# Linear attention inside a fused transformer block: the sum over heads on TensorE with the identity

## The chip, the cores and the metric

One Trainium2 chip, one of its cores. The metric is the time in microseconds (us) of one execution of the whole program on the device. The engines are TensorE (PE, its weight loads PEld), VectorE (DVE), ScalarE (ACT), GpSimd (POOL) and SyncE (SP); each works through its own queue in order, and they meet at semaphores.

## The reference

The input `x` is 4 x 1024 x 128 (4096 rows). It goes through half an attention and mixture-of-experts block (`f1`), a block of linear attention and an MLP, and the first kind again (`f2`):

```
x = x + 0.5 * ffn(layernorm(x))      # causal attention, H=16 heads of 8, then top-2 of 8 experts
x = x + attn(layernorm(x))           # below
x = x + 0.5 * ffn(layernorm(x))

# attn, for each row by itself (h heads, d and e within a head, HD = 8)
fq, fk = elu(q) + 1, elu(k) + 1
kv  = einsum('bhnd,bhne->bnde', fk, v)        # summed over the 16 heads
qkv = einsum('bhnd,bnde->bhne', fq, kv)
qk  = einsum('bhnd,bnd->bhn', fq, fk.sum(heads))
attn = (qkv / (qk + 1e-6)) @ wo + bo;  x = q_x + attn
out = x + gelu(ln(x) @ fc_w + fc_b) @ proj_w + proj_b
```

So the linear attention mixes heads within a row, never rows: for each of the 4096 rows, a matrix of 8 x 8 (and the sum of `fk`, the ninth column) is summed over 16 heads and applied to each head's `fq`.

## The kernel before, in words

Rows lie on the 128 partitions; a tile is 128 rows, a quad is four tiles, and there are eight quads. The first expert phase (`experts("f1")`, 597 to 1314 us of the profiled execution) does three things side by side: the expert blocks of `f1` (23 blocks of 128 gathered rows in each of four groups), the routing of later groups ("front"), and, quad by quad, everything between `f1` and `f2`, the linear attention among it.

The order is written out by hand in steps `n` of nine places `k`. In step `n` quad `n - A` (A = 2) is combined from its experts' results, normalised and projected to q, k and v; quad `n - BB` (BB = 3) goes through the sum over heads (`attend`), the output projection and the second layernorm; quad `n - C` (C = 4) through the MLP. So the attention of the eight quads is in steps 3 to 10. Every engine has the same double loop over `n` and `k` and takes its part of each. Blocks: 16 of a group's 23 come in an even step, 7 at k = 0 to 3 of the odd step after it, in steps 0 to 7. In each k TensorE does the jobs `turn` (transposing a block's rows), `up(b)`, `down(b-1)`, then the parts of quads C, BB, A, then front, then the last `down` of this k. Steps 3 and 5 also send a group's rows: GpSimd issues, after each of its four turns `t`, four indirect DMAs (`send`, L439).

The attention of one tile `t`: GpSimd writes the products `fk * v` of all heads, [H, HD, VW] with VW = 9 (the ninth column of `vx` is one), 1152 numbers a row, to `pr1` (L1433). VectorE's `attend(m, t)`, at k = t, then reduces them over the heads to `kv` (L1276), multiplies by `fq` (L1281, the weighing, with `kvt` read transposed, so with a step of VW = 9 elements), reduces over d (L1284), and divides (L1286 to L1292). GpSimd's order in a step is product 0, product 1, then for quad A the two operations `gs` (L1439, L1441, after `norm0`), product 2, product 3, then the gathers of the next quad (L1418), then a copy (L1453). `pr1` has two places, so product t waits for the sum of tile t - 2.

VectorE's order in a step, as far as it matters: k = 0 `combine` (L1266, waits for the gathered rows) and its moments, `attend` 0; k = 1 `norm0` (L404, L407; after ScalarE's root, L400), `attend` 1; k = 2 `x += gs` (L1339) and its moments, front's sum (L1248), `attend` 2; k = 3 `norm1`, `attend` 3; k = 4 `norm_twice`, and quad C's `down2` result (L1383); k = 6 and 7 `o_summed` (L1322) and q, k, v out of PSUM (L1356, L1358); k = 8 `feat` (L1369). The blocks' results (`results(b)`, L1306) come at the start and at the end of each k. VectorE reads strided out of PSUM in one place, `place_rows` (L470): 64 counts, read with a step of E = 8 elements.

PSUM has eight banks: one for `turn`, UP_PLACES = 3 for `up`, two for `down`, and two left as a ring that all other uses take in the order of a list (`ring`); a use waits until its bank's previous use has been emptied (`EMPTIED_BY`). `gelu(b)` on ScalarE waits for `down(b-2)`; `up(b)` waits for `gelu(b - UP_PLACES)`. The MLP's first product comes in four chunks (L1088, k = 0 to 2), its second is `down2` (L1095, 16 matmuls, k = 3).

## Time and profile before

| | us |
|---|---|
| three timed runs, median (lowest to highest) | 2250.32 (2243.64 to 2263.01) |
| the profiled execution, its own time | 2240.21 |
| span of the profile | 2238.5 |
| busy: PE / PEld / DVE / ACT / POOL | 1619.6 / 976.2 / 1503.1 / 1188.4 / 715.2 |
| mean granted TensorE clock | 0.829 |

The times in the profile are those of the profiled execution; 1.7 us of its time lie outside the span. "Busy" is the time in which an engine executes something; what it waited for stands in brackets in the order of time, as `[idle before <-releaser]`. A fp32 matmul appears as two records, so 16 matmuls are "x32". The clock is a share of 2.4 GHz.

### The profile page before, as it was taken

The numbers are of one execution on the slowest core, as the hardware profiler recorded it, in microseconds if no ns is written. First come the engines' busy times: TensorE is split into PE (matmuls) and PEld (weight loads), VectorE is DVE, ScalarE is ACT, GpSimd is POOL, SyncE is SP. The second block draws the span as 40 slices with busy tenths as digits, with TensorE's granted clock in tenths as the row PEclk, the third lists the DMA queues.
The fourth block names the chain that finished last, engine by engine and source line by source line (L and its number), as shares of the span: only waits on it lengthen the run. The fifth ranks groups of instructions, "written<-read, shape, count | busy, mean of one in ns | idle before, by whom it ended". The sixth has DMA issues, their size and how long they took to land. (4 is left out here: it accounts for less than half of the span.)

```text
span 2238.5 us, 36386 instructions
## 1 busy us (share of the span) xinstructions
PE 1619.6 (72%) x11170; PEld 976.2 (44%) x11170; DVE 1503.1 (67%) x4548; ACT 1188.4 (53%) x2877; POOL 715.2 (32%) x930
## 2 busy tenths in 40 slices
PE   2569999999766746757633437999999994976680
PEld 1223333333366735646522213343433333975680
DVE  5558888889241679678989827888888835253332
ACT  3147777777534534635522223777777762554350
POOL 2013222322261353353252210323232215244623
PEclk9579999999768868878766665999999975997885
DMA  3382112120057632425200013020202001966681
GB/s 79 67 193 33 35 30 38 23 36 1 1 201 245 194 117 91 153 93 166 68 19 0 0 22 54 15 44 21 45 20 45 8 1 51 360 232 200 212 290 38
DMA packets 132060, 198.31 MB, mean 89 GB/s; under 512 B 21107, under 2 KB 95901, under 8 KB 131869
## 3 DMA queue, kind: packets, MB, share of 16 engines
q1 hardware_dynamic: 91736, 164.35, 26.3%
q0 software_dynamic: 8192, 16.79, 2.3%
q10 hardware_dynamic: 31940, 14.85, 2.3%
q8 instruction: 92, 1.51, 0.3%
q14 instruction: 100, 0.81, 0.1%
HBM read 137.96 MB, written 33.31 MB: 77 GB/s over the span
## 5 line engine op out<-in xcount | busy, mean ns | idle before, releaser
L713 ACT ACTIVATE f_pt<-ps 128x512 f32<-128x512 f32 (+3 forms) x1536 | 658.7, 502 | 291.1 <-PE ps L666 283.7
L757 DVE CUSTOM_DVE_ANT_0 f_junk<-ps,sb_mask 128x256 bf16<-128x256 f32 (+3 forms) x1024 | 450.7, 485 | 134.0 <-PE ps L637 130.6
L666 PE MATMUL ps<-f_qt,f_ka 32*128 32x512 f32 (+3 forms) x1536 | 446.9, 452 | 33.8 <-ACT f_pt L713 32.0
L637 PE MATMUL ps<-f_ka,f_qs 32*128 32x512 f32 (+3 forms) x1536 | 348.9, 462 | 73.0 <-DMA f_ka<-f_raw 41.0
L680 PE MATMUL ps<-f_pt,f_va 128*9 128x512 f32 (+3 forms) x3072 | 339.6, 516 | 0.2
L763 DVE TENSOR_REDUCE f_partial<-ps 128x2 f32<-128x1024 f32 x256 | 309.3, 1219 | 26.5 <-PE ps L637 24.7
L1171 ACT ACTIVATE f_experts_h<-ps,f_experts_wb 128x128 f32<-128x128 f32 x736 | 209.5, 373 | 198.3 <-PE ps L1062 186.7
L666 PEld LDWEIGHTS ps<-f_qt,f_ka 32*128 32x128 f32 x1536 | 207.5, 189 | 226.6 <-ACT f_pt L713 189.5
L637 PEld LDWEIGHTS ps<-f_ka,f_qs 32*128 32x128 f32 x1536 | 150.8, 194 | 307.9 <-DVE f_partial L763 85.5
L1072 PE MATMUL ps<-f_experts_wb,f_experts_h 128*128 128x128 f32 x1472 | 227.6, 305 | 64.0 <-DVE f_experts_yb L1306 49.2
L816 POOL TENSOR_TENSOR sb_gate<-sb_cst 128x1 f32<-128x1 f32 x256 | 49.4, 193 | 664.9 <-ACT f_pt L713 664.9
L1072 PEld LDWEIGHTS ps<-f_experts_wb,f_experts_h 128*128 128x128 f32 x1472 | 208.2, 218 | 79.7 <-issue 57.6
L1062 PE MATMUL ps<-f_experts_xbt,f_experts_wb 128*128 128x128 f32 x1472 | 227.4, 305 | 11.0 <-DMA f_experts_wb<-weights 10.6
L1062 PEld LDWEIGHTS ps<-f_experts_xbt,f_experts_wb 128*128 128x128 f32 x1472 | 209.7, 220 | 15.8 <-DMA f_experts_wb<-weights 15.4
L1418 POOL DMA_INDIRECT f_experts_yab<-rows_out,sb_place x128 | 129.1, 1009 | 175.8 <-DMA rows_out<-f_experts_yb 127.2
L818 POOL TENSOR_SCALAR_AFFINE_SELECT f_pt<-f_pt 128x512 f32<-128x512 f32 x256 | 162.5, 635 | 35.0 <-issue 1.5
L439 POOL DMA_INDIRECT rows_in<-sb_o,sb_place x128 | 131.6, 1028 | 59.1 <-issue 35.6
L1306 DVE TENSOR_TENSOR f_experts_yb<-ps,f_experts_wb 128x128 f32<-128x128 f32 x184 | 51.6, 288 | 145.9 <-PE ps L1072 109.4
L1054 PE MATMUL ps<-sb_cst,f_experts_xb 128*128 128x128 f32 x184 | 57.9, 314 | 104.7 <-ACT f_experts_xbt L1159 59.8
L400 ACT ACTIVATE sb_sds<-sb_ves 128x4 f32<-128x4 f32 x64 | 12.3, 204 | 187.6 <-DVE sb_ves L396 187.5
L1433 POOL TENSOR_TENSOR f_experts_pr<-f_experts_feat,f_experts_vx 128x1152 f32<-128x1152 f32 x32 | 84.6, 2657 | 13.1 <-DVE f_experts_feat L1369 9.7
L1300 DVE COPY f_experts_xbt<-ps 128x128 f32<-128x128 f32 x92 | 26.6, 289 | 85.4 <-PE ps L1054 85.4
(169 smaller groups left out, 2096.4 us busy)
## 6 DMA issues: line engine op xcount, KB each, us to landing
f_experts_wb<-weights SPq DMA_DIRECT2D x184, 578.0 KB, 5.4
f_experts_xb<-rows_in SPq DMA_DIRECT2D x184, 64.0 KB, 4.4
rows_out<-f_experts_yb ACTq DMA_DIRECT2D x184, 64.0 KB
f_qs<-f_hi SPq DMA_DIRECT2D x256, 32.0 KB
f_ka<-f_hi SPq DMA_DIRECT2D x256, 32.0 KB
rows_in<-sb_mask SPq DMA_DIRECT2D x4, 1472.0 KB
f_xt<-sb_ft SPq DMA_DIRECT2D x8, 512.0 KB, 2.9
f_qs<-f_raw SPq DMA_DIRECT2D x128, 32.0 KB
```

The source lines that it names most:

```text
L439: nc.gpsimd.indirect_dma_start(rows_in[g][:, :], bass.IndirectOffsetOnAxis(ap=place[:, T, i:i + 1], axis=0), o[:, T, :], None).then_inc(s[ ...
L637: last = nc.tensor.matmul(ps[:, c0:c0 + kk1 - kk0], qs[strip(h), g, i * P:(i + 1) * P], ka[strip(h), g, kk0:kk1], start=True, stop=True)
L666: nc.tensor.matmul(bank(bank_at(it, a), width), ka[strip(h), g, j * P:(j + 1) * P], qt[strip(h), n % 2, c0:c0 + width], start=True, stop=T ...
L680: last = nc.tensor.matmul(ps[STRIP * h:STRIP * h + VW1, col:col + width], va[:, j, g * G4 + h, :], pt[:, slot(n, (half, j)), h, 0:width], ...
L713: nc.scalar.activation(pt[:, slot(n, it.x), head_of(it, a), 0:width], bank(bank_at(it, a), width), ACT.Exp, scale=SCALE).then_inc(bank_don ...
L757: last = nc.vector.tensor_tensor_reduce(junk[:, it.du % 2, a, 0:width], ps[:, at + a * BANK:at + a * BANK + width], mask[:, BANK - width:B ...
L763: nc.vector.tensor_reduce(partial[:, i - 4, x, 2 * it.y:2 * it.y + 2], both, AX.X, ALU.max).then_inc(unit_done[it.du % 2], 1)
L818: nc.gpsimd.affine_select(out=corner, in_=corner, compare_op=ALU.is_ge, fill=0.0, base=0, pattern=[[0, G4], [1, P]], channel_multiplier=-1 ...
L1062: last = nc.tensor.matmul(ps[:, col:col + ROWS], wb[:, b % W_PLACES, c * P:(c + 1) * P], xbt[:, b % T_PLACES, :], start=True, stop=True)
L1072: last = nc.tensor.matmul(ps[:, col:col + P], h1[:, b % 2, c, j * P:(j + 1) * P], wb[:, b % W_PLACES, w_at:w_at + D], start=c == 0, stop=c ...
L1171: last = nc.scalar.activation(h1[:, b % 2, c, :], ps[:, col:col + ROWS], ACT.Gelu_apprx_tanh, bias=wb[:, at, BB1_AT + c:BB1_AT + c + 1])
L1418: nc.gpsimd.indirect_dma_start(yab[:, m % 2, t, i, :], None, rows_out[g][:, :], bass.IndirectOffsetOnAxis(ap=place[:, 4 * m + t, i:i + 1], ...
```

## The change

The sum over heads leaves VectorE. TensorE multiplies the products by the identity and accumulates the 16 heads in PSUM: for tiles 0 and 1 of a quad at k = 1 (`kv0`) and for tiles 2 and 3 at k = 2 (`kv1`), 16 matmuls each with 2 x 72 columns. VectorE no longer has L1276; the weighing reads the sum from PSUM, still with a step of nine; `attend` 0 and 1 are at k = 1, 2 and 3 at k = 2. The sum over d stays. `pr1` has four places, so GpSimd's products no longer wait within a quad. In this phase UP_PLACES is two, and the ring has three banks and two more uses; in `f2` it is as before.

```diff
--- before.py
+++ after.py
@@ -337,7 +337,7 @@
         X_AHEAD = X_PLACES - 4 if ROWS == P else 2
-        UP_PLACES, DOWN_BANKS = (3, 2) if ROWS == P else (2, 1)
+        DOWN_BANKS = 2 if ROWS == P else 1
         UP_BANKS = FC * ROWS // BANK
...
@@ -916,6 +916,8 @@
             SPAN = 13 if linear else QUADS_OF * LAST
+            UP_PLACES = 3 if ROWS == P and not linear else 2
             KA = 0 if linear else 4
...
@@ -932,8 +934,9 @@
                 vx = own("vx", [P, 4, H, VW])
-                pr1, pr2 = own("pr1", [P, 2, H, HD, VW]), own("pr2", [P, H, VW, HD])
-                kv, res, den = own("kv", [P, HD, VW]), own("res", [P, H, VW]), own("den", [P, H])
+                pr1, pr2 = own("pr1", [P, 4, H, HD, VW]), own("pr2", [P, H, VW, HD])
+                res, den = own("res", [P, H, VW]), own("den", [P, H])
                 os_, ot, z2, ht = own("os", [P, 4, D]), own("ot", [P, BANK]), own("z2", [P, 4, D]), own("ht", [P, BANK])
...
@@ -978,7 +981,7 @@
             EMPTIED_BY = {"turn_x": ("xt_kept", 1, 0), "down2": ("mlp_summed", 1, 0), "turn_o": ("ot_ready", 1, 0),
-                          "prod_o": ("o_summed", 1, 0), "turn_z2": ("ht_ready", 1, 0), "turn_z": ("zt_ready", 1, 0),
+                          "prod_o": ("o_summed", 1, 0), "kv0": ("weighed", 4, 1), "kv1": ("weighed", 4, 3), "turn_z2": ("ht_ready", 1, 0), "turn_z": ("zt_ready", 1, 0),
                           "turn_f": ("otf_ready", 1, 0), "prod_f": ("f_summed", 1, 0), "turn_zf": ("htf_ready", 1, 0),
...
@@ -990,7 +993,8 @@
                         for m in quads_at(n, BB):
-                            ring += [(use, m) for use, place_ in (("turn_o", 5), ("prod_o", 6), ("turn_z2", 8)) if place_ == k]
+                            ring += [(use, m) for use, place_ in (("kv0", 1), ("kv1", 2), ("turn_o", 5), ("prod_o", 6),
+                                                                  ("turn_z2", 8)) if place_ == k]
                         for m in quads_at(n, A):
...
@@ -1100,6 +1104,16 @@
                                 for m in quads_at(n, BB):
+                                    if k in (1, 2):
+                                        i = k - 1
+                                        at = bank_of("kv" + str(i), m) * BANK
+                                        done(pe, "outer", m * 4 + 2 * i + 1)
+                                        for h in range(H):
+                                            last = nc.tensor.matmul(ps[:, at:at + 2 * HD * VW].rearrange("p (t n) -> p t n", t=2), ident,
+                                                                    pr1[:, 2 * i:2 * i + 2, h, :, :].rearrange("p t d e -> p t (d e)"),
+                                                                    start=h == 0, stop=h == H - 1)
+                                        last.then_inc(s["kv_summed"], 1)
                                     if k == 5:
...
@@ -1270,17 +1284,14 @@
                     def attend(m, t):
-                        k = m * 4 + t
-                        done(dve, "outer", k)
-                        nc.vector.tensor_reduce(kv[:, :, :].rearrange("p d e -> p (d e)"),
-                                                pr1[:, t % 2, :, :, :].rearrange("p h d e -> p (d e) h"), AX.X, ALU.add).then_inc(s["kv_summed"], 1)
-                        done(dve, "kv_summed", k)
+                        i = t // 2
+                        at = ring_bank("kv" + str(i), m) * BANK + t % 2 * HD * VW
+                        done(dve, "kv_summed", m * 2 + i)
                         fq = feat[:, t, 0:D].rearrange("p (h a d) -> p h a d", a=1, d=HD)
-                        kvt = kv[:, :, :].rearrange("p (a d) e -> p a e d", a=1)
+                        kvt = ps[:, at:at + HD * VW].rearrange("p (a d e) -> p a e d", a=1, d=HD)
                         nc.vector.tensor_tensor(pr2[:, :, :, :], fq.to_broadcast([P, H, VW, HD]), kvt.to_broadcast([P, H, VW, HD]),
                                                 ALU.mult).then_inc(s["weighed"], 1)
-                        done(dve, "weighed", k)
+                        dve.drain()
                         nc.vector.tensor_reduce(res[:, :, :], pr2[:, :, :, :], AX.X, ALU.add)
...
@@ -1389,8 +1400,9 @@
                                 for m in quads_at(n, BB):
-                                    if k < 4:
-                                        attend(m, k)
+                                    if k in (1, 2):
+                                        for t in (2 * k - 2, 2 * k - 1):
+                                            attend(m, t)
                                 for m in quads_at(n, C):
...
@@ -1427,10 +1439,10 @@
                                     done(pool, "featured", m)
-                                    done(pool, "kv_summed", m * 4 + t - 2)
+                                    done(pool, "kv_summed", (m - 1) * 2 + t // 2)
                                     fk = feat[:, t, D:2 * D].rearrange("p (h d a) -> p h d a", h=H, a=1)
                                     v = vx[:, t, :, :].rearrange("p h (a e) -> p h a e", a=1)
-                                    nc.gpsimd.tensor_tensor(pr1[:, t % 2, :, :, :], fk.to_broadcast([P, H, HD, VW]),
+                                    nc.gpsimd.tensor_tensor(pr1[:, t, :, :, :], fk.to_broadcast([P, H, HD, VW]),
                                                             v.to_broadcast([P, H, HD, VW]), ALU.mult).then_inc(s["outer"], 1)
...
```

## Rows read from the trace of the kernel before

**Rows 1.** Groups of instructions by line, whole span: products, weighing, sum over heads

```profile
L1433 POOL TENSOR_TENSOR f_experts_pr<-f_experts_feat,f_experts_vx 128x1152 f32<-128x1152 f32 x32 | 84.6, 2657 | 13.1 <-DVE f_experts_feat L1369 9.7 <-DVE f_experts_kv L1276 3.3
...
L1281 DVE TENSOR_TENSOR f_experts_pr<-f_experts_feat,f_experts_kv 128x1152 f32<-128x1152 f32 x32 | 73.7, 2304 | 1.1
...
L1276 DVE TENSOR_REDUCE f_experts_kv<-f_experts_pr 128x72 f32<-128x1152 f32 x32 | 71.0, 2219 | 2.7 <-POOL f_experts_pr L1433 2.7
```

**Rows 2.** Busy time of each engine in steps 3 to 8, clock, DMA

```profile
core 0: us, PE busy (x) PEld busy (x) DVE busy (x) ACT busy (x) POOL busy (x), PEclk, DMA share, GB/s
775.10:839.35 64.25, 33.08 (x149) 28.04 (x150) 51.65 (x100) 21.21 (x50) 36.78 (x29) 0.66 0.39 126
839.35:932.20 92.85, 60.71 (x397) 53.50 (x396) 73.24 (x210) 46.73 (x110) 33.89 (x24) 0.84 0.39 121
932.20:1000.70 68.50, 40.80 (x200) 31.51 (x199) 56.46 (x117) 31.97 (x66) 35.37 (x28) 0.71 0.34 111
1000.70:1069.30 68.60, 50.59 (x339) 44.72 (x338) 57.18 (x127) 40.71 (x100) 26.18 (x17) 0.86 0.50 157
1069.30:1130.30 61.00, 37.60 (x181) 27.33 (x179) 53.08 (x117) 29.66 (x56) 20.67 (x15) 0.74 0.15 47
1130.30:1186.90 56.60, 19.02 (x68) 13.36 (x68) 52.75 (x111) 11.04 (x18) 22.43 (x15) 0.62 0.03 10
...
```

**Rows 3.** Waits, 600 to 1320 us

```profile
DVE f_experts_acc L1266 <- DMA f_experts_yab<-rows_out,sb_place: 37.6, 4, 17.4
```

**Rows 4.** Order of time, step 8; start, length, engine, operation, idle before

```profile
1129.19 4.39 POOL L1433 TENSOR_TENSOR f_experts_pr<-f_experts_feat,f_experts_vx 128x1152 f32<-128x1152 f32 x2
...
1137.31 2.20 DVE L1276 TENSOR_REDUCE f_experts_kv<-f_experts_pr 128x72 f32<-128x1152 f32 x1
...
1143.81 0.29 DVE L1292 TENSOR_TENSOR f_experts_os<-f_experts_res,f_experts_den 128x128 f32<-128x128 f32 x1
...
1146.82 1.27 POOL L1441 TENSOR_TENSOR f_experts_gs<-f_experts_gs,sb_rows 128x512 f32<-128x512 f32 x1
...
1154.46 0.68 DVE L1339 TENSOR_TENSOR sb_x<-sb_x,f_experts_gs 128x512 f32<-128x512 f32 x1
...
1156.78 2.20 DVE L1276 TENSOR_REDUCE f_experts_kv<-f_experts_pr 128x72 f32<-128x1152 f32 x1
...
1163.70 1.11 DVE L407 TENSOR_SCALAR sb_xn<-sb_x,sb_mvs,sb_ves 128x128 f32<-128x128 f32 x4
...
1171.54 1.11 PE L323 MATMUL ps<-sb_cst,f_experts_os 128*128 128x128 f32 x4 [24.75 <-DVE f_experts_os L1292]
```

**Rows 5.** Single operations, shortest/median/longest ns, first and last start

```profile
L470 DVE TENSOR_REDUCE sb_count<-ps x8: 214/221/225, 617.0 to 2080.7; 128x8 f32<-128x64 f32 x8
...
L1284 DVE TENSOR_REDUCE f_experts_res<-f_experts_pr x32: 1352/1353/1354, 785.5 to 1272.1; 128x144 f32<-128x1152 f32 x32
...
L1322 DVE TENSOR_TENSOR sb_xn<-sb_xn,ps x8: 675/684/689, 823.4 to 1278.3; 128x512 f32<-128x512 f32 x8
```

**Rows 6.** Order of time, 16 matmuls of 128 columns, after idling and warm

```profile
1140.27 6.52 PE L1095 MATMUL ps<-sb_pj_s,f_experts_h 128*128 128x128 f32 x32 [6.90 <-ACT f_experts_h L1180]
...
1253.51 3.84 PE L1095 MATMUL ps<-sb_pj_s,f_experts_h 128*128 128x128 f32 x32 [0.78 <-ACT f_experts_h L1180]
```

**Rows 7.** Order of time, step 6

```profile
1007.73 0.17 DVE L396 TENSOR_SCALAR sb_ves<-sb_mvs 128x4 f32<-128x4 f32 x1
...
1011.14 1.92 PE L1088 MATMUL ps<-f_experts_ht,sb_fc_s 128*128 128x512 f32 x2
...
1043.09 0.29 DVE L1292 TENSOR_TENSOR f_experts_os<-f_experts_res,f_experts_den 128x128 f32<-128x128 f32 x1
...
1043.73 2.04 PE L1072 MATMUL ps<-f_experts_wb,f_experts_h 128*128 128x128 f32 x8 [4.05 <-DVE f_experts_yb L1306]
```

**Rows 8.** Order of time, step 10

```profile
1244.28 4.39 POOL L1433 TENSOR_TENSOR f_experts_pr<-f_experts_feat,f_experts_vx 128x1152 f32<-128x1152 f32 x2
...
1274.09 0.29 DVE L1292 TENSOR_TENSOR f_experts_os<-f_experts_res,f_experts_den 128x128 f32<-128x128 f32 x1
```

**Rows 9.** Order of time, GpSimd, one of the sends of step 5

```profile
952.81 0.97 POOL L439 DMA_INDIRECT rows_in<-sb_o,sb_place  x1 [0.31 <-issue]
```

## The prediction

> **What bounds the kernel now.** I read the groups of instructions by line first, then the first expert phase cut into its steps, then the waits of that stretch, and last the order in time inside single steps. The groups show that the sum over heads (L1276) costs VectorE 71.0 us in 32 reductions, the weighing (L1281) 73.7 us, and GpSimd's products (L1433) 84.6 us [rows 1]. All lie in steps 3 to 10 of the first expert phase, 775 to 1282 us; nothing else in the kernel touches them. Cut by step [rows 2], VectorE is busy 51.7 of 64.3 us in step 3, 73.2 of 92.9 in step 4, 56.5 of 68.5, 57.2 of 68.6 and 53.1 of 61.0 in steps 5 to 7, and 52.8 of 56.6 in step 8, which has no FFN blocks left (step 9 is like it). What VectorE still idles in the even steps is mostly a wait for gathered rows, 37.6 us in 4 times, one of them ahead of step 2 [rows 3]. So VectorE is the bound of the stretch, most purely in steps 8 and 9. TensorE is busy 19.0 of 56.6 us in step 8 at a granted clock of 0.62, but 60.7 of 92.9 and 50.6 of 68.6 in steps 4 and 6 at 0.84 and 0.86 [rows 2]; there it is second.
>
> **What is removed.** Per quad four reductions with their gaps go, 4 x 2.24 = 9.0 us, 32 x 2.22 = 71.0 us over the kernel. VectorE is in order and the bound, so all of it is on the path unless something else becomes late. One `attend` now takes from the start of L1276 to the end of L1292, 1137.31 to 1144.10, of which the next instruction overlaps 0.1: 6.7 us [rows 4]. Without the reduction it is 4.5 us.
>
> **What the weighing costs from PSUM.** Its second operand was `kv` in SBUF, read with a step of nine elements; it becomes PSUM, with the same step. No row shows this operation on PSUM. Nearest rows [rows 5]: L1281 takes 2.30 us on the mean for 1152 elements and the strided reduction L1276 2.22 [rows 1], while the contiguous reduction of 1152 (L1284) takes 1.353. So in SBUF the stride costs 0.87 us or a little more. L470 reduces 64 elements out of PSUM with a step of eight and takes 221 ns; from there to L1284 the slope is (1353 - 221) / 1088 = 1.04 ns an element, the contiguous rate, with no sign of a stride penalty (one of 0.75 ns an element would have shown as 48 ns). A tensor_tensor of 512 with one operand in PSUM takes 684 ns (L1322); 640 elements more at 1.04 make 1.35 us. So the weighing costs between 1.35 us (PSUM free of the penalty) and 2.2 to 2.3 us (as now). I take 1.35, because L470 is the only strided read of PSUM in the trace; an attend is then 3.6 us, and 4.5 at the other end, which is a rival below. The Trainium skill (SBUF — State Buffer, Specifications (TRN2)) says that SBUF is read in lines of 16 bytes, that each step to a new line costs, and that PSUM's lines are 8 bytes: by that rule a step of 36 bytes would be dear in both, against what L470 shows.
>
> **What is added on TensorE.** Two groups per quad, each of 16 matmuls (32 records) with 144 moving columns. The nearest row is L1095, also 16 fp32 matmuls in 32 records but with 128 columns: 3.84 us when TensorE had just been busy (1253.51), 6.52 after it had idled (1140.27) [rows 6]. Times 144/128 that is 4.3 warm and 7.3 cold. Wholly at the lower level the eight records of L1072 at 1043.73 took 2.04 us [rows 7], so 32 of them with 144 columns 9.2; ends 4.3 and 9.2. I take 4.3 where FFN blocks run and 7 where TensorE stood before. 16 groups make 69 to 147 us of TensorE time, beside VectorE's work as far as TensorE is idle.
>
> **The new wait.** Before, one product was enough for VectorE to begin. Now `attend(0)` needs products 0 and 1 and a TensorE group, and `attend(2)` needs products 2 and 3, which stand in GpSimd's queue behind the two `gs` operations, which need `norm0`. In the old order two attends covered ScalarE's square root and GpSimd's shift; now `norm0` comes at once, 6.7 us earlier, and its wait for the root is bare: I count 1.8 us from the variance to the end of `norm0`, 1.3 for the four tensor_scalar with their reciprocal (1163.70 in [rows 4] is the like) and 0.5 put in for ScalarE. Behind a waiting kv group on TensorE stand the last `down` of the same k and all later blocks; ScalarE then waits for those blocks.
>
> **Step 8 (and 9).** Products 0 and 1 end at 1133.6, the variance is ready at 1137.3 [rows 4]. kv0 runs from 1133.6 to 1138 to 1141; `norm0` ends at 1139.1; I start the attends at 1140. Two attends: 1147.2. Adding `gs` and its moments, 2.35 (1154.46 to 1156.78 [rows 4]): 1149.6. Meanwhile `gs` is ready at 1139.2 + 2 x 1.3 = 1141.8, products 2 and 3 at about 1146.8 (they took 4.39 for two undisturbed), kv1 after a pause of TensorE 7 more: 1153.8. VectorE stalls 4.2 us. Two attends 7.2 and `norm1` 1.4: 1162.4. Before, that point was 1171.5 [rows 4]. Gain 9.1 us, twice: 18. With the dear weighing 7.4 each, since the stall absorbs most of it: 15.
>
> **Step 10** has no block and no quad in front, so all four products run together from 1244.3, 2.2 each [rows 8]. kv0 can start at 1248.7 and end about 1254.5, and kv1 follows. Four attends 14.4: 1268.9, against 1274.4 [rows 8]. Gain 5.4; with the dear weighing 2.
>
> **Steps 6 and 7 (blocks).** In step 6 the variance is there at 1007.9, but the MLP chunk ahead of kv0 starts only at 1011.14, behind a transposition that waits for ScalarE, and ends at 1013.1 [rows 7]. kv0, cold, ends at 1020: VectorE, done with `norm0` at 1010, stalls 10 us, more than the first reductions cost it. Two attends, results and moments: 1030.2. kv1 comes after four half blocks (0.95 each), ScalarE's table load and gelu and a chunk, about 10 us behind kv0: 1030.6. Two attends, results, `norm1`: 1039.4, against 1043.3 [rows 7]. On VectorE's side 4.0 us; with the dear weighing 0.6. Step 7 is the same, and after k = 3 has no block, so it keeps the 4. Step 6 has ten more blocks behind it, and before it TensorE idled only 4.05 us in this region waiting for VectorE (to 1043.73 [rows 7]); the added groups use that up, so I count 1 for step 6 and, with the ranking work and `prod_f` behind kv1, 1 for step 4 (dear weighing: -1 each).
>
> **Steps 3 and 5** send rows: between product 1 and product 2, and between 2 and 3, GpSimd issues four indirect DMAs each of 1.28 us [rows 9]. Product 3 is then 2.6 + 2 x 5.1 + 2 x 2.2 = 17 us behind `norm0`, 19 with its stalls, and kv1 ends 4.3 later. In step 5 (`norm0` 940.2, worked as above) this is 963.5, attends and `norm1` 972.5 to 975 against 976.4: gain 2.5, dear 1. The sends behind product 3 move with it and are not waited for inside the step. Step 3 alike.
>
> **Costed at nothing.** The upper-projection buffer falls from three banks to two: `up(b)` then waits for gelu(b-2), but `down(b-2)`, which stands ahead of it in TensorE's queue, already waits for the same gelu. The ring grows from two banks to three, kv0 and kv1 take two more uses: kv0 and kv1 need banks that gelu chunks 0 and 2 have emptied, earlier than the products are there; `down2` now waits for the second weighing, `turn_z` for the fourth, both done before. If that cover fails, `down2` has some 10 us before L1383 needs it. `qkv1` no longer waits for `o_summed`, worth at most 1 us. Four product buffers instead of two: GpSimd waited for the old ones 3.3 us in all, in step 10, counted there. The second expert phase keeps its banks. The exit from the even steps' gather wait shifts with the results of the last block at k = 4, and so passes a gain on.
>
> **Sum.** 2.5 + 1 + 2.5 + 1 + 4 + 9.1 + 9.1 + 5.4 = 34.6 us, by the profiled execution 2240.2 - 35 = 2205. The median of the three timed runs is 10 us above that execution (2250.3, spread 2243.6 to 2263.0), and I forecast on that median: 2216.
>
> **Rivals.**
> A. The weighing stays at 2.2 us from PSUM. The same steps give 1 - 1 + 1 - 1 + 0.6 + 7.4 + 7.3 + 2 = 17 us: 2233. For it: L1276 and L1281 both pay for their stride; against it: L470. Chance 0.25. (The line rule of the Trainium skill, named above, would be its reason.)
> B. The waits take more than I allow, but TensorE still catches up: kv groups all at the lower clock (9.2), which in steps 3 to 7 moves both pairs of attends 2 to 5 us later and wipes out those gains, and halves steps 8 to 10. Gain 5 to 15: about 2240. For it: the clock of 0.62 in step 8. Chance 0.15.
> C. Slower: TensorE becomes the bound of steps 3 to 7. It is in order, kv1 stands for GpSimd's sends and shifts, and blocks queue behind it. Busy time there is 33.1 + 60.7 + 40.8 + 50.6 + 37.6 = 222.8 of 355.2 us [rows 2]. If none of its idle time can be used, ten groups add 43 us (warm) to 92 (cold); less 24 us of steps 8 to 10 that is +19 to +68: 2270 to 2318. It decides as soon as a kv group plus its wait is longer than TensorE's idle time in the step's remainder. Against it: TensorE waits for VectorE in the same steps (4.05 us before 1043.73 [rows 7]) and would wait less. Chance 0.08.
> D. The cover is better than I think: kv groups warm everywhere, and TensorE's shorter waits let blocks run earlier too. Then steps 3 to 7 give 5 each, 8 and 9 give 11, 10 gives 8: 55 us, 2195. Chance 0.07.
>
> **How the numbers follow.** The forecast has 0.45. A measurement of this kernel can tell about 1% (22 us) from no change. The forecast, D and a sliver of A lie below 2228: faster 0.58. B, most of A: within 1% 0.34. C: slower 0.08. The range reaches from D's 2195 over the forecast and A and B to 2245, leaving C and the far edge of D out.
>
> **What would show it.** No L1276 in the profile; L1281 with `ps` as input, near 1.35 or 2.2 us (separates A); kv groups of 32 records at 4.3 or above 7 us; VectorE idle before L1281 for TensorE, about 10 us in step 6, 4 in step 8; step 8 and 9 near 47.5 us, step 7 near 57, step 6 near 67; the phase ending about 35 us earlier. I am wrong if steps 3 to 7 together grow, if the kv groups wait long for banks instead of products, or if the gather waits lengthen by what VectorE saves.

## The result

The changed kernel takes 2191.27 us (median of 4 runs, 2176.12 to 2198.78) against 2250.07 for the kernel before: a ratio of 0.9723, 95% interval [0.9654, 0.9792], and 59 us in the medians. The medians here are over all runs of a kernel, while the ratios leave out the profiled execution and those in a slower state that some executions show. The forecast was 2216, a gain of 34, and its range ended at 2195, so the time lies below it. The profiled execution took 2187.69 us, with a span of 2185.9.

Where the time went is read first from the length of each step, from one first `combine` to the next, in both traces. The last column is from the `combine` of step 9 to the first load of `f2`; the phase is the whole expert phase of `f1`, from the end of its attention to that load.

| us | n = 3 | 4 | 5 | 6 | 7 | 8 | 9 and 10 | phase |
|---|---|---|---|---|---|---|---|---|
| before | 64.2 | 92.9 | 68.5 | 68.6 | 61.0 | 56.6 | 127.6 | 719.2 |
| after | 59.9 | 79.4 | 61.9 | 60.8 | 55.2 | 45.5 | 111.6 | 654.5 |
| gain | 4.4 | 13.4 | 6.6 | 7.8 | 5.8 | 11.1 | 15.9 | 64.7 |
| forecast | 2.5 | 1 | 2.5 | 1 | 4 | 9.1 | 14.5 | 34.6 |

The spans differ by only 52.6 us, because the attention of `f2`, which the change doesn't touch, took 547.2 us in this execution and 534.0 in that of before. In two more profiled executions of the changed kernel it took 534.0 and 533.9, so this 13 us is scatter; the phase was 651.2 and 650.9 there, against 654.5.

The same stretches of after by engine (columns as in [rows 2]), steps 3 to 8:

```profile
774.27:834.13 59.86, 40.37 (x214) 36.49 (x215) 35.63 (x96) 20.93 (x50) 33.98 (x29) 0.73 0.43 136
834.13:913.57 79.44, 62.47 (x468) 56.64 (x467) 59.27 (x207) 49.34 (x117) 28.18 (x21) 0.94 0.43 135
913.57:975.50 61.93, 40.11 (x250) 34.83 (x249) 40.64 (x113) 27.38 (x53) 36.02 (x31) 0.81 0.41 131
975.50:1036.32 60.82, 53.25 (x406) 48.64 (x407) 41.05 (x123) 42.69 (x108) 21.14 (x16) 0.97 0.57 177
1036.32:1091.51 55.19, 41.24 (x245) 33.26 (x244) 38.52 (x113) 28.85 (x56) 18.69 (x15) 0.83 0.18 53
1091.51:1136.98 45.47, 25.43 (x131) 19.97 (x130) 41.85 (x106) 11.32 (x18) 18.94 (x15) 0.80 0.04 12
```

Against [rows 2], VectorE lost 16 us of busy time in each of steps 3, 5 and 6 and 14 in step 4. TensorE's grew by 2.7 us in step 6, though two groups of 5.06 and 4.08 us came in; the granted clock went from 0.86 to 0.97, so the rest of TensorE's work took 6.5 us less. In step 4 the numbers are 1.8 us and 0.84 to 0.94.

The groups by line, whole span (answering to [rows 1] and [rows 5]): weighing, products, TensorE's sum.

```profile
L1292 DVE TENSOR_TENSOR f_experts_pr<-f_experts_feat,ps 128x1152 f32<-128x1152 f32 x32 | 43.2, 1350 | 60.3 <-PE ps L1113 60.2
L1445 POOL TENSOR_TENSOR f_experts_pr<-f_experts_feat,f_experts_vx 128x1152 f32<-128x1152 f32 x32 | 70.6, 2224 | 6.9 <-DVE f_experts_feat L1380 6.7
L1113 PE MATMUL ps<-f_experts_pr,sb_cst 128*128 128x144 f32 x512 | 80.7, 326 | 23.5 <-POOL f_experts_pr L1445 23.5
```

The sum over heads is gone from VectorE, the weighing costs 1350 ns instead of 2304, and GpSimd's product 2224 instead of 2657. The new wait is in the first row: 60.2 us, in 9 places.

Step 6 in order of time (answers to [rows 7]):

```profile
981.86 1.12 DVE L407 TENSOR_SCALAR f_experts_ze<-f_experts_acc,sb_mvs,sb_ves 128x128 f32<-128x128 f32 x4
...
984.27 0.30 PE L1058 MATMUL ps<-sb_cst,f_experts_xb 128*128 128x128 f32 x1 [2.39 <-ACT f_experts_xbt L1173]
984.40 1.77 PE L1092 MATMUL ps<-f_experts_ht,sb_fc_s 128*128 128x512 f32 x2
985.97 5.06 PE L1113 MATMUL ps<-f_experts_pr,sb_cst 128*128 128x144 f32 x32
...
991.07 1.36 DVE L1292 TENSOR_TENSOR f_experts_pr<-f_experts_feat,ps 128x1152 f32<-128x1152 f32 x1 [8.10 <-PE ps L1113]
...
996.65 4.08 PE L1113 MATMUL ps<-f_experts_pr,sb_cst 128*128 128x144 f32 x32
...
1001.17 1.35 DVE L1292 TENSOR_TENSOR f_experts_pr<-f_experts_feat,ps 128x1152 f32<-128x1152 f32 x1
```

Here the chain is as foretold: kv0 stands behind a chunk of the MLP (L1092) and a transposition that waits for ScalarE (L1058), VectorE stalls 8.1 us (forecast 10), kv1 ends 9.7 us after kv0 (forecast 10.6) and is not waited for. What is not as foretold is behind it: the step ends 7.8 us earlier, not 1.

Step 8 (answers to [rows 4]):

```profile
1094.89 4.16 PE L1113 MATMUL ps<-f_experts_pr,sb_cst 128*128 128x144 f32 x32 [1.04 <-POOL f_experts_pr L1445]
...
1100.19 1.35 DVE L1292 TENSOR_TENSOR f_experts_pr<-f_experts_feat,ps 128x1152 f32<-128x1152 f32 x1
...
1102.92 4.38 POOL L1445 TENSOR_TENSOR f_experts_pr<-f_experts_feat,f_experts_vx 128x1152 f32<-128x1152 f32 x2
1103.07 2.10 DVE L1297 TENSOR_SCALAR f_experts_den<-f_experts_res 128x16 f32<-128x16 f32 x1
...
1105.57 1.89 DVE L1303 TENSOR_TENSOR f_experts_os<-f_experts_res,f_experts_den 128x128 f32<-128x128 f32 x1
...
1107.45 5.81 PE L1113 MATMUL ps<-f_experts_pr,sb_cst 128*128 128x144 f32 x32 [7.55 <-POOL f_experts_pr L1445]
...
1113.71 1.35 DVE L1292 TENSOR_TENSOR f_experts_pr<-f_experts_feat,ps 128x1152 f32<-128x1152 f32 x1
```

kv1 is ready at 1113.3, when VectorE gets there at 1113.7: the stall of 4.2 us is absent. Instead two small operations, 0.17 and 0.29 us elsewhere, took 2.10 and 1.89, each until one of GpSimd's products had ended.

### The profile page after: what moved, and what is told of

Read it like the earlier page. It is cut to its first block and busy times, and to the rows that moved or that the text cites. A ratio compares the mean times of both kernels' runs of the same rounds, so it can differ in the third digit from the quotient of the medians.

```text
span 2185.9 us, 37423 instructions
## 1 busy us (share of the span) xinstructions
PE 1668.3 (76%) x11682; PEld 1023.6 (47%) x11682; DVE 1394.4 (64%) x4516; ACT 1189.0 (54%) x2877; POOL 690.4 (32%) x930
## 5 line engine op out<-in xcount | busy, mean ns | idle before, releaser
L666 PE MATMUL ps<-f_qt,f_ka 32*128 32x512 f32 (+3 forms) x1536 | 452.2, 457 | 34.0 <-ACT f_pt L713 31.6
L637 PE MATMUL ps<-f_ka,f_qs 32*128 32x512 f32 (+3 forms) x1536 | 354.2, 469 | 70.9 <-DMA f_ka<-f_raw 39.5
L680 PE MATMUL ps<-f_pt,f_va 128*9 128x512 f32 (+3 forms) x3072 | 349.7, 530 | 0.1
L1076 PE MATMUL ps<-f_experts_wb,f_experts_h 128*128 128x128 f32 x1472 | 212.4, 291 | 29.3 <-ACT f_experts_h L1185 15.2
L1066 PE MATMUL ps<-f_experts_xbt,f_experts_wb 128*128 128x128 f32 x1472 | 218.8, 297 | 8.9 <-DMA f_experts_wb<-weights 8.7
L1076 PEld LDWEIGHTS ps<-f_experts_wb,f_experts_h 128*128 128x128 f32 x1472 | 194.5, 205 | 36.1 <-ACT f_experts_h L1185 17.8
L1066 PEld LDWEIGHTS ps<-f_experts_xbt,f_experts_wb 128*128 128x128 f32 x1472 | 200.0, 211 | 14.2 <-DMA f_experts_wb<-weights 13.3
L1430 POOL DMA_INDIRECT f_experts_yab<-rows_out,sb_place x128 | 126.8, 990 | 187.2 <-DMA rows_out<-f_experts_yb 151.3
L439 POOL DMA_INDIRECT rows_in<-sb_o,sb_place x128 | 125.0, 977 | 59.5 <-issue 35.7
L1058 PE MATMUL ps<-sb_cst,f_experts_xb 128*128 128x128 f32 x184 | 57.0, 310 | 111.3 <-ACT f_experts_xbt L1173 61.9
L1317 DVE TENSOR_TENSOR f_experts_yb<-ps,f_experts_wb 128x128 f32<-128x128 f32 x184 | 51.4, 289 | 138.9 <-PE ps L1076 106.5
L1113 PE MATMUL ps<-f_experts_pr,sb_cst 128*128 128x144 f32 x512 | 80.7, 326 | 23.5 <-POOL f_experts_pr L1445 23.5
L1113 PEld LDWEIGHTS ps<-f_experts_pr,sb_cst 128*128 128x128 f32 x512 | 79.8, 227 | 34.8 <-issue 33.8
```

Source lines behind the costliest of these rows:

```text
L637: last = nc.tensor.matmul(ps[:, c0:c0 + kk1 - kk0], qs[strip(h), g, i * P:(i + 1) * P], ka[strip(h), g, kk0:kk1], start=True, stop=True)
L666: nc.tensor.matmul(bank(bank_at(it, a), width), ka[strip(h), g, j * P:(j + 1) * P], qt[strip(h), n % 2, c0:c0 + width], start=True, stop=T ...
L680: last = nc.tensor.matmul(ps[STRIP * h:STRIP * h + VW1, col:col + width], va[:, j, g * G4 + h, :], pt[:, slot(n, (half, j)), h, 0:width], ...
L1066: last = nc.tensor.matmul(ps[:, col:col + ROWS], wb[:, b % W_PLACES, c * P:(c + 1) * P], xbt[:, b % T_PLACES, :], start=True, stop=True)
L1076: last = nc.tensor.matmul(ps[:, col:col + P], h1[:, b % 2, c, j * P:(j + 1) * P], wb[:, b % W_PLACES, w_at:w_at + D], start=c == 0, stop=c ...
L1113: last = nc.tensor.matmul(ps[:, at:at + 2 * HD * VW].rearrange("p (t n) -> p t n", t=2), ident, pr1[:, 2 * i:2 * i + 2, h, :, :].rearrange ...
```

## The experiments

Two theories stood after the result. The forecast's own: in steps 4 and 6 TensorE takes over as the bound, and something else in the change (the third bank of the ring, the clock) paid for it. Its rival: VectorE is the bound there too, TensorE's added work is free, and the terms of 1 us were wrong. Step lengths of all runs, read as above (the two repeats of the changed kernel agree with after within 1.5 us in each step; e6, kv0 early and the products first, is shown in its second run, and its first had the same phase, 640.3):

| us | n = 3 | 4 | 5 | 6 | 7 | 8 | 9 and 10 | phase |
|---|---|---|---|---|---|---|---|---|
| e1, idle matmuls | 63.8 | 95.3 | 67.3 | 68.5 | 61.4 | 55.8 | 126.8 | 717.1 |
| e7, three times as many | 68.2 | 109.3 | 72.5 | 77.4 | 69.2 | 56.1 | 132.4 | 765.4 |
| e2, banks alone | 64.2 | 85.0 | 67.9 | 68.5 | 61.0 | 55.8 | 126.2 | 705.9 |
| e3, no sum | 58.4 | 83.4 | 60.1 | 61.4 | 53.7 | 49.3 | 114.1 | 662.5 |
| e4, weighing from SBUF | 64.8 | 81.6 | 67.2 | 64.2 | 56.9 | 50.0 | 120.0 | 684.7 |
| e5, kv0 at k = 0 | 67.5 | 84.7 | 70.4 | 62.8 | 54.3 | 46.5 | 115.0 | 681.6 |
| e6, and products first | 45.4 | 85.2 | 51.4 | 60.0 | 53.5 | 47.3 | 115.0 | 640.3 |
| e8, products first alone | 51.3 | 89.8 | 55.5 | 67.2 | 58.9 | 46.4 | 113.2 | 667.9 |

**e1: TensorE's added work alone.** The kernel before, with the same matmuls on constants into a spare bank; the ring stays at two banks.

```
-        UP_PLACES, DOWN_BANKS = (3, 2) if ROWS == P else (2, 1)
+        DOWN_BANKS = 2 if ROWS == P else 1
...
+            UP_PLACES = 3 if ROWS == P and not linear else 2
...
-            RING_BANKS = 8 - RING_BANK
+            RING_BANKS = 2
...
+                                    if k in (1, 2):
+                                        for h in range(H):
+                                            nc.tensor.matmul(ps[:, 7 * BANK:7 * BANK + 2 * HD * VW], ident, cst[:, 0:2 * HD * VW],
+                                                             start=h == 0, stop=h == H - 1)
```

> The kernel before, with the 16 matmuls of 144 columns added at k = 1 and k = 2 of steps 3 to 10, but on constants and into a bank that nobody reads (the upper projection has two banks for it); the sum over heads stays on VectorE and the output is the reference's. It adds TensorE's work of the change and nothing else. Theory F (the forecast's: the groups use up TensorE's idle time in steps 4 and 6): steps 4 and 6 become 3 to 8 us longer, the kernel 5 to 40 us slower than before. Theory K (the groups raise the granted clock, and TensorE's other work gets back what they cost): the clock of steps 3 to 8 rises from 0.62 to 0.86 by 0.1, the steps keep their length within 1 us each or become shorter, the kernel within 5 us of before or faster by up to 15.

2247.33 us against 2252.83, ratio 0.9984 [0.9944, 1.0024]. Steps 4 and 6 of it by engine, columns as before:

```profile
844.89:940.20 95.31, 68.05 (x462) 62.42 (x461) 73.53 (x210) 47.65 (x112) 34.01 (x24) 0.84 0.38 118
1007.48:1076.02 68.54, 56.23 (x405) 50.19 (x404) 57.15 (x127) 41.08 (x100) 26.13 (x17) 0.93 0.51 157
```

In step 6 TensorE is busy 56.2 instead of 50.6 us and the step is as long as before (68.5 and 68.6); step 4 grows 2.4, more than theory K allowed and less than theory F's 3, but the phase is no longer. So in step 6 and over the phase the added matmuls are free, and the forecast's theory falls. The clock in step 6 is 0.93 instead of 0.86, and with the added work the step stays as it was, VectorE being busy 57 of its 68.5 us; in step 4 the clock stays at 0.84 and TensorE is simply busy 7.3 us more.

**e7: three times as many**, `range(3 * H)` in the same place.

> As e1_dummy (the kernel before with idle matmuls on constants), but three times as many: 48 matmuls of 144 columns at each of the two places of a step, 24 us of TensorE time at full clock in a step of 57 to 93. e1_dummy showed that 8 us a step are free. Here TensorE would be busy 74 of 68 us in step 6 and 85 of 93 in step 4, so it must become the bound there: steps 4 and 6 10 to 25 us longer, steps 8 and 9 still within 3 us, the kernel 40 to 90 us slower. If even this is free in step 6, busy time in the trace says nothing of TensorE's room.

2292.29 us, ratio 1.0178 [1.0107, 1.0248]. Step 6 by engine, and VectorE's wait for the blocks (52.2 us in 31 times in the kernel before):

```profile
1032.31:1109.67 77.36, 69.28 (x534) 63.80 (x535) 55.73 (x126) 42.77 (x108) 24.36 (x16) 0.97 0.44 139
```

```profile
DVE f_experts_yb L1311 <- PE ps L1073: 93.6, 46, 6.2
```

Now TensorE is the bound, busy 69.3 of 77.4 us at 0.97, and the phase is 46 us longer: 16.4 in step 4, 8.8 in step 6 (forecast 10 to 25 each). So the state that rival C describes exists, but somewhere between one and three times what the change adds.

**e2: the banks alone** (the first two edits of e1, the ring at three banks).

> The kernel before, with two banks for the upper projection and three in the ring in the first expert phase, and nothing else. The forecast put this at no cost and at most 1 us of gain: the expert phase keeps its 717 us within 3, the ratio is 0.997 to 1.003. Rival: the looser ring lets q, k, v leave PSUM earlier in each of eight steps, 1 to 2 us a step, 8 to 15 us in all, which would be part of the gain that the forecast missed.

2246.27 us, ratio 0.9982 [0.9942, 1.0022]: nothing that this measurement tells from no change. The phase is 13.3 us shorter in the profiled execution, 7.9 of it in step 4, where the expectation allowed 3 us over the phase and its rival had 1 to 2 us in every step. In the kernel before, TensorE stood there for a bank that VectorE's L1383 had not emptied:

```profile
891.06 1.09 PE L323 MATMUL ps<-sb_cst,sb_o 128*128 128x128 f32 x4 [7.95 <-DVE f_experts_y L1383]
```

In e2 no such wait is in the step, and another in the same step, for L491 (5.6 us in the kernel before), is 1.1. After shows both as e2 does. The forecast had the third bank under what costs nothing. What the bank gives inside the change isn't shown: the change with two banks wasn't run.

**e3: VectorE relieved of the sum, nothing put on TensorE.** The kernel before without L1276; the weighing reads a constant tile in SBUF, so the sum over heads isn't computed.

```
+                    if linear:
+                        nc.vector.memset(kv[:, :, :], 1.0)
...
-                        nc.vector.tensor_reduce(kv[:, :, :].rearrange("p d e -> p (d e)"),
-                                                pr1[:, t % 2, :, :, :].rearrange("p h d e -> p (d e) h"), AX.X, ALU.add).then_inc(s["kv_summed"], 1)
-                        done(dve, "kv_summed", k)
...
-                                    done(pool, "kv_summed", m * 4 + t - 2)
+                                    done(pool, "outer", m * 4 + t - 2)
```

> The kernel before with the sum over heads left out: L1276 is gone, the weighing reads a constant tile in SBUF with the same step, attend stays one per k. No TensorE work is added and no wait. Theory F: VectorE is the bound only in steps 8 to 10, in steps 4 and 6 TensorE takes over, so of the 71 us about 9 per step in 3, 5, 7 to 10 but only 1 to 3 in 4 and 6 come back, 55 to 60 us. Theory V (VectorE is the bound of all eight steps, through the waits of ScalarE and TensorE on it): 9 us in each step, steps 4 and 6 too, 68 to 75 us or more.

2197.24 us, ratio 0.9753 [0.967, 0.9837], the phase 56.7 us shorter for 71.0 us of reductions. Steps 4 and 6 by engine:

```profile
844.23:927.65 83.42, 57.69 (x397) 51.74 (x396) 64.35 (x206) 46.76 (x110) 28.53 (x21) 0.86 0.42 131
987.72:1049.09 61.37, 49.34 (x342) 43.62 (x343) 48.40 (x122) 42.66 (x108) 25.30 (x16) 0.92 0.56 176
```

Step 4 gives back 9.5 us for 8.9 us of reductions and step 6 7.2: VectorE's work is on the path there, almost in full, as theory V has it. The 68 to 75 us that V wanted over all steps are not reached; steps 3, 7 and 8 give 5.8, 7.3 and 7.3. For step 4 there are thus two causes, which alone give 9.5 (here) and 7.9 us (e2), while the change gives 13.4. They overlap: in e3, still with two banks, TensorE's wait for `down2`'s reader is down to 5.1 us from 8.0.

**e4: the cheap weighing taken away.** The changed kernel, where the weighing reads a constant tile in SBUF, set once as in e3, with the same step of nine (its second operand isn't the sum).

```
-                        kvt = ps[:, at:at + HD * VW].rearrange("p (a d e) -> p a e d", a=1, d=HD)
+                        kvt = kv[:, :, :].rearrange("p (a d) e -> p a e d", a=1)
```

> The changed kernel, but the weighing reads a constant tile in SBUF with a step of nine in place of the sum in PSUM (so the sum that TensorE makes is not used, and the output not the reference's); all waits and the kv groups stay. If the cheap weighing out of PSUM (1.35 us against 2.2) carries its share, the weighing goes back to 2.2 us, VectorE gets 27 us more work, and the kernel is 17 us (by the forecast's steps, where stalls absorb part) to 27 us slower than the changed one: about 2208 to 2218. If the stride alone does not make the price, the weighing takes 1.35 here too, and the time is that of the changed kernel.

2203.0 us, ratio 0.9778 [0.9695, 0.9862]; the single operations (shortest/median/longest ns) here and in the changed kernel:

```profile
L1296 DVE TENSOR_TENSOR f_experts_pr<-f_experts_feat,f_experts_kv x32: 2176/2218/4206, 792.3 to 1235.8; 128x1152 f32<-128x1152 f32 x32
```

```profile
L1292 DVE TENSOR_TENSOR f_experts_pr<-f_experts_feat,ps x32: 1340/1349/1356, 791.2 to 1205.6; 128x1152 f32<-128x1152 f32 x32
```

The place of the operand is worth 0.87 us an operation. That a second operand in SBUF costs this by itself is excluded by L1339 of the kernel before, which adds two contiguous operands of 512 in SBUF in 678 ns, where L1322 with one in PSUM takes 684 [rows 5]; it is the step of nine in SBUF. The longest, 4206, began 0.1 us after one of GpSimd's products and was held up as well. The phase is 30.2 us longer; VectorE's groups differ by 75.2 - 43.2 = 32.0, so nearly all of it is on the path. In the medians it is 12 us against the first set of the changed kernel and 17 to 18 against the repeats below (2185.24 and 2185.6), with overlapping intervals, where the expectation had 17 to 27. The phase is the better witness: the spans differ by no more than 14.5 us mainly because the attention of `f2` took 530.4 here and 547.2 there.

**The changed kernel again**, beside e5 to e7.

> The changed kernel again, unaltered, on the same chip as the next three, so that they can be set against it: 0.965 to 0.979 of before, an expert phase of 655 us within 8.

2185.24 us, ratio 0.9688 [0.9629, 0.9746], phase 651.2.

**e5: kv0 a place earlier**, to take away VectorE's stall of 60.2 us.

```
-                            ring += [(use, m) for use, place_ in (("kv0", 1), ("kv1", 2), ("turn_o", 5), ("prod_o", 6),
+                            ring += [(use, m) for use, place_ in (("kv0", 0), ("kv1", 2), ("turn_o", 5), ("prod_o", 6),
...
-                                    if k in (1, 2):
-                                        i = k - 1
+                                    if k in (0, 2):
+                                        i = k // 2
```

> The changed kernel with kv0 issued at the end of TensorE's k = 0 instead of k = 1, ahead of the two or three blocks that wait for ScalarE there. Theory W (VectorE's stall of 8 to 9 us before the weighing in steps 3 to 7 is TensorE's queue: kv0 stands behind a transposition that waits for ScalarE, which waits for VectorE's variance): the stall goes in steps 3 to 7, 30 to 45 us of VectorE time come back, but what is next, ScalarE's and TensorE's blocks, takes half of it: the expert phase 15 to 35 us shorter than the changed kernel's, total near 2165. Theory T (TensorE's time itself is what VectorE waits for): the stall moves to the blocks, the phase stays within 5 us.

2212.44 us, ratio 0.9827 [0.9781, 0.9873]: 27 us slower than the changed kernel beside it. That is against theory W, which had 15 to 35 us of gain in the phase. The stall did fall, from 60.2 to 38.2 us, but TensorE now waits, with all blocks behind it. Step 5, order of time (the view ends inside the last group, which has 32 records and takes 5.77 us), and TensorE's waits for products over the phase (23.5 us in 5 times in after):

```profile
936.18 2.22 POOL L1445 TENSOR_TENSOR f_experts_pr<-f_experts_feat,f_experts_vx 128x1152 f32<-128x1152 f32 x1
...
938.55 6.19 PE L1113 MATMUL ps<-f_experts_pr,sb_cst 128*128 128x144 f32 x32 [6.77 <-POOL f_experts_pr L1445]
...
945.67 0.29 DVE L1317 TENSOR_TENSOR f_experts_yb<-ps,f_experts_wb 128x128 f32<-128x128 f32 x1 [7.23 <-PE ps L1076]
...
966.72 3.57 PE L1113 MATMUL ps<-f_experts_pr,sb_cst 128*128 128x144 f32 x14 [11.66 <-POOL f_experts_pr L1445]
```

```profile
PE ps L1113 <- POOL f_experts_pr L1445: 44.5, 6, 13.0
```

VectorE's wait is only handed on: it stands for the block at 945.67 instead. In steps 3 and 5 the products are what is late, behind the sends. The edit does a second thing, which shows in steps 6 to 10: with kv0 ahead of the MLP's third chunk in the ring of three, kv1 gets the bank that kv0 had, and not a chunk's. TensorE waits there for the second weighing (L1292), 21.8 us in 5 times; in after this wait doesn't exist.

**e6: e5 with GpSimd's four products in a row**, ahead of `gs` and of the sends.

```
-                        for t in range(4):
-                            if linear:
-                                for m in quads_at(n, BB):
+                        if linear:
+                            for m in quads_at(n, BB):
+                                for t in range(4):
...
-                            if t == 1:
+                        for t in range(4):
+                            if t == (0 if linear else 1):
```

> As e5_kv0_early, and GpSimd makes its four products before the two gs operations and the sends. Then kv1 no longer waits for gs (7.6, 6.4, 4.1 and 4.4 us in the changed kernel in steps 8, 9, 5 and 3), and gs comes later only where the products outlast norm0. Theory W: another 3 to 15 us off the expert phase, since part of those waits was not in front of VectorE anyway; total near 2160. Rival: sends in steps 3 and 5 begin later and the blocks of steps 4 and 6 wait for their rows, +5 to +15 us in step 4 or 6.

2169.7 us, ratio 0.9629 [0.9591, 0.9666]. The phase is 41 us shorter than in e5 where 3 to 15 was expected, and the rival's longer steps 4 and 6 aren't there (85.2 and 60.0 against 84.7 and 62.8).

**e8: the products in a row alone**, kv0 and kv1 at k = 1 and 2 as in the changed kernel. With it ran the changed kernel for the third time, and e6 for the second.

> The changed kernel with one thing moved on GpSimd alone: its four products of a quad are issued one behind the other ahead of gs and of the sends; kv0 and kv1 stay on TensorE at k = 1 and k = 2. The run with kv0 at k = 0 and the products first gained 14 us in step 3 and 11 us in step 5 (45.7 and 51.2 us against 59.5 and 62.0) but lost 5.6 in step 4, 1.6 in step 8 and 3.3 in the last stretch (85.0, 47.2 and 115.0 against 79.4, 45.6 and 111.7). Theory S (the sends between products 1 and 3 hold kv1 back in steps 3 and 5, and the early place of kv0 is a loss of its own, since TensorE stands at it with blocks queued behind): here both are had, steps 3 and 5 near 46 and 52 us, step 4 near 79, steps 8 and 9 at 45 to 46, about 2160 us or a ratio near 0.960. Rival theory G (gs, which now waits for all four products, comes later in steps 6 to 10 and delays x += gs and norm1; steps 3 and 5 gained only through the early kv0): steps 3 and 5 near 60 us, steps 8 and 9 near 47 or more, time 2185 to 2195.

> The changed kernel once more, on the same chip as the run with the products first, for its interval. Every theory: 2180 to 2195 us, ratio 0.968 to 0.975.

> Products first with kv0 at k = 0, once more on this chip. Theory S (the early kv0 is a loss of its own): 8 to 12 us slower than products first with kv0 at k = 1, near 2170 us. Rival: equal to it within 3 us, if the early kv0 costs in one step what it saves in another.

e8 took 2196.84 us, ratio 0.976 [0.9726, 0.9794]; the changed kernel 2185.6, 0.9747 [0.9699, 0.9796]; e6 2174.4, 0.9656 [0.9622, 0.969]. Theory S, near 2160 us for e8 and 8 to 12 more for e6, is wrong, and so is the rival that had both equal. It has the direction in steps 3 and 5 (51.3 and 55.5 us against 59.9 and 61.9 in after, where it said 46 and 52) and not in the others: step 4 takes 89.8 us against 79.4 and step 6 67.2 against 60.8. Rival G blamed a late `gs`, but `x += gs` (L1350) never waits for GpSimd in this phase of e8. Where step 6 lost is in its first instructions, e8 and then the changed kernel (whose view begins inside the second of two products):

```profile
985.28 8.74 POOL L1445 TENSOR_TENSOR f_experts_pr<-f_experts_feat,f_experts_vx 128x1152 f32<-128x1152 f32 x4
986.28 8.69 DVE L1280 SCALAR_TENSOR_TENSOR f_experts_acc<-f_experts_yab,sb_part,sb_o 128x128 f32<-128x128 f32 x4 [8.69 <-DMA f_experts_yab<-rows_out,sb_place]
```

```profile
975.20 2.21 POOL L1445 TENSOR_TENSOR f_experts_pr<-f_experts_feat,f_experts_vx 128x1152 f32<-128x1152 f32 x1
975.50 2.85 DVE L1280 SCALAR_TENSOR_TENSOR f_experts_acc<-f_experts_yab,sb_part,sb_o 128x128 f32<-128x128 f32 x4 [6.40 <-DMA f_experts_yab<-rows_out,sb_place]
```

The first four instructions of `combine` take 2.85 us beside one product and 8.69 beside four; one of the four lasted 7.90, until the fourth product had ended. That is 5.8 of the 6.4 us of step 6. In step 4 `combine` takes 4.3 us more, and three small operations of the ranking (in e8 L479, L484 and L488) last 1.81, 1.75 and 2.03 us beside the next quad's products instead of 0.23, 0.17 and 0.17: 9.3 of the 10.4 us. Over the phase the first half of `combine` costs VectorE 42.8 us in e8, 36.9 in e6 and 22.2 in the changed kernel, and what follows comes later by that. e6 pays it too (step 4 at 85.2), but kv0 is at the head of the step, so VectorE's stall before the weighing shrinks to 21.6 us and the steps with sends to 45.4 and 51.4. That e6 gains from both and neither edit alone does is measured; how the 28 us between e8 and e6 in the phase divide over stall and blocks I leave open. e6 beats the changed kernel in the medians of both sets, 2169.7 against 2185.2 and 2174.4 against 2185.6, the intervals apart in the second and overlapping in the first; in the second, two of the changed kernel's six runs were at 2207 us, and the other four have a median of 2178.7. Its phase is 11 us shorter than that of the repeats in both its profiled executions. Those two executions were nevertheless 11 and 22 us longer in all than the changed kernel's beside them (2192.86 and 2189.26 against 2181.91 and 2167.64), because the stretch ahead of the phase took 19 and 25 us more and the attention of `f2` 10 more, which no edit touches. It is the fastest version that was run by its medians; how large its lead is stays uncertain.

## Why the forecast was wrong

**Right: the bound and the direction.** VectorE's busy time in the phase fell from 509.8 to 398.8 us, 111 where 71 + 32 x 0.95 = 101 was forecast; most of the difference is operations that GpSimd no longer holds up, below.

**Right: the weighing.** 1.35 us was forecast from the one strided PSUM row (L470 of [rows 5]), and 1340 to 1356 ns measured. Rival A falls, and e4 shows that the price of 2.2 us belongs to the SBUF operand. The Trainium skill (SBUF — State Buffer, Specifications (TRN2)) states a penalty for each new line of 16 bytes in SBUF and gives PSUM lines of 8 bytes. For SBUF the trace agrees (2218 ns with a step of 36 bytes). If the penalty is carried over to PSUM, as the prediction did, a step of 36 bytes should cost there too; read by VectorE it shows none (1349), and the measurement decides.

**Right, somewhat high: TensorE's groups.** 4.08 to 5.06 us in step 6, 4.16 and 5.81 in step 8, up to 6.92 in all, against 4.3 warm and 7 cold. Rival B (9.2) is in none of the 16 groups.

**Right in direction, 3.4 us low: the steps without blocks.** Step 8 11.1 against 9.1, steps 9 and 10 15.9 against 14.5. The chain was not quite the one foretold: the stall of 4.2 us foretold for step 8 was absent, because kv1 was ready 21.8 us into the step and not 23.5 (it took 5.8 us, not 7), and VectorE, held by the products, came at 22.2 and not at 19.3.

**Wrong: steps 4 and 6.** The step that failed is "before it TensorE idled only 4.05 us in this region waiting for VectorE ...; the added groups use that up, so I count 1 for step 6 and, with the ranking work and `prod_f` behind kv1, 1 for step 4". Measured: 7.8 and 13.4, together 21.2 instead of 2, 19 of the 30 us that the sum was short. The 4.05 us were one gap taken for all the slack. [Rows 2] had it otherwise: TensorE was idle 18.0 of 68.6 us in step 6 and 32.1 of 92.9 in step 4, at clocks of 0.86 and 0.84. e1 shows that two groups a step cost nothing in step 6 and at most 2.4 us in step 4, e3 that the steps give up what VectorE is relieved of, and the trace of after that 9.1 us of groups raised TensorE's busy time in step 6 by 2.7, at a clock of 0.97.

**Wrong: the third bank.** "The ring grows from two banks to three" stood among what is costed at nothing, its only gain put at "at most 1 us" for `qkv1`. e2 gives 7.9 us in step 4, in one profiled execution; its ratio can't be told from no change. The wait of 7.95 us for L1383 was in the trace of before and was not read. How much of the 13.4 us of step 4 is the bank's stays open, since the change with two banks wasn't run.

**Mis-sized: steps 3, 5 and 7.** 4.4, 6.6 and 5.8 where 2.5, 2.5 and 4 stood, 7.8 us together. That kv1 waits for the sends was right: with the products in a row steps 3 and 5 shrink by another 8.6 and 6.4 us (e8).

**Left out: VectorE and GpSimd in each other's way.** The products went from 2657 to 2224 ns on the mean (longest 4251 to 2265), the first half of `combine` from 862 to 755, the division (L1292, now L1303) from 531 to 392. In before seven of the 32 products lasted 4.17 to 4.25 us, each begun while a weighing ran. One of them, with the product behind it, in step 6 of before:

```profile
1018.47 2.60 DVE L1281 TENSOR_TENSOR f_experts_pr<-f_experts_feat,f_experts_kv 128x1152 f32<-128x1152 f32 x1
...
1018.93 6.40 POOL L1433 TENSOR_TENSOR f_experts_pr<-f_experts_feat,f_experts_vx 128x1152 f32<-128x1152 f32 x2
```

Two products take 6.40 us here and 4.39 undisturbed. None of the products of after is held. The Trainium skill (SBUF — State Buffer, Who interferes with whom) says that a VectorE instruction with two SBUF inputs and a GpSimd instruction that reads SBUF exclude each other, and that one with at most one SBUF input outside certain modes doesn't. The weighing from PSUM has one, and stays within 1340 to 1356 ns, though only two of the 32 met a product; from SBUF (e4) it has two, and the five that met a product had a median of 2785 ns and a longest of 4206. There the trace agrees. One input is no safeguard by itself: reductions beside products kept their 1353 ns, but L1297, with one input, took 2.10 us in step 8. The sends gain as well: beside a weighing from SBUF one takes 2.85 us in step 5 of before and 2.84 to 2.87 in e4, which differs from after only in that operand, and in after they take 0.96 to 1.01. What this is worth in steps 3 and 5 wasn't taken apart.

**The range.** D, the case "the cover is better than I think" with 55 us in the phase, was nearest to the truth (64.7 in the phase, 59 in the medians) and had 0.07; the range's end sat exactly on it, with nothing beyond. Its own steps were not right either: 25 us in steps 3 to 7, where 38.0 was measured, and 30 in steps 8 to 10, where it was 27.0.

## What to carry to other kernels

An engine's slack in a step is its idle time over the whole step, not the one gap that the order of time shows; here that was a quarter to a third of the step, and a test with idle work told what fits in (the added work once did, three times it did not). When a step's buffers change in number, look in the trace for the wait that the present number causes before it is costed at nothing. And of an operation moved from SBUF to PSUM count two things, its own time and that it no longer shuts out GpSimd: the order in which GpSimd works beside VectorE's two-input operations cost e8 5.8 us in step 6 and 20.6 over the phase.

## What the runs showed of the hardware

- A read with a step of nine elements costs VectorE 1349 ns for 1152 elements from PSUM and 2218 from SBUF.
- Beside GpSimd's product of 2.2 us each, a VectorE operation can last until the product has ended: 2.10 us for one on 16 elements that takes 0.17 elsewhere, and 7.90 us for one that met four products in a row (e8). Reductions (1353 ns) and the weighing from PSUM (1354 ns) beside a product take no longer.
- The other way round, a product begun during a weighing from SBUF lasts 4.2 us instead of 2.2, and a send 2.85 instead of 0.97.
- In step 6 TensorE's granted clock rose from 0.86 to 0.93 with the idle groups (e1), to 0.92 with no added matmul but a shorter step (e3), and to 0.97 in the changed kernel, where the mean of the unchanged matmuls of `down` over the whole kernel fell from 305 to 291 ns. In step 4 the idle groups left it at 0.84.
